# Each 128 by 512 product issued as two products of 256 columns with the same stationary tile

### What is the reference?

```python
N, C = 4096, 128                               # x: (N, C), evecs = adj: (N, N), float32
x_spec = jnp.einsum('nk,nc->kc', evecs, x)     # phase 1
coefs = jnp.exp(-evals * t_eff)[:, None]
out = jnp.einsum('nk,kc->nc', evecs, coefs * x_spec)   # phase 2
return _layernorm(x + out, axis=-1)
```

### What was edited?

Every product is issued as two, one for each half of the columns of the piece and of the bank. Both name the same stationary tile. Only the first half of the first product of a bank carries the start flag; the semaphores are raised by the second half. The transposes and the warm-up products are as they were.

```diff
+            def halves_product(acc, side, part, start, stop):
+
+                for j in range(2):
+                    half = slice(j * HALF, (j + 1) * HALF)
+                    mm = nc.tensor.matmul(acc[:, half], side, part[:, half], start=start and j == 0, stop=stop,
+                                          skip_group_check=True)
+                return mm
+
             def hi_products(u, h):
...
-                    nc.tensor.matmul(acc, side_hi[:, tile], part, start=k == 0, stop=False)
+                    halves_product(acc, side_hi[:, tile], part, k == 0, False)
...
-                    mm = nc.tensor.matmul(acc, side_lo[:, tile], part, start=False, stop=False)
+                    mm = halves_product(acc, side_lo[:, tile], part, False, False)
...
             def lo_products(u, h):
...
-                    mm = nc.tensor.matmul(acc, side_hi[:, k * C:(k + 1) * C], a_lo[:, u % SPLIT, i * W:(i + 1) * W],
-                                          start=False, stop=k == TILES - 1)
+                    mm = halves_product(acc, side_hi[:, k * C:(k + 1) * C], a_lo[:, u % SPLIT, i * W:(i + 1) * W],
+                                        False, k == TILES - 1)
```

### Where does the old version spend its time?

How to read it: one execution, slowest core, us unless ns; L and a number is a source line. 1 busy time by engine, 2 the same in 40 slices (tenths; PEclk the granted TensorE clock), 3 DMA queues, 4 the chain that set the end, 5 groups by cost and what they waited for, 6 DMA issues and landing times.

```text
span 371.7 us, 4356 instructions
## 1 busy us (share of the span) xinstructions
PE 362.5 (98%) x1616; PEld 297.4 (80%) x1616; DVE 330.8 (89%) x316; ACT 271.0 (73%) x222; POOL 0.7 (0%) x6
## 2 busy tenths in 40 slices
PE   8899999999999999999999999999999999999993
PEld 6687788878888888888888888888888888888882
DVE  4898889899889987999989998999999899998973
ACT  4887778787688767889977777767767767667641
POOL 0000000000000000000000000000000000000000
PEclk9999999999999999999999999999999999999997
DMA  7999999999999999999999999999999999999700
GB/s 251 415 410 410 423 421 407 425 421 421 419 423 419 421 421 421 413 380 427 420 420 403 416 351 397 402 331 428 353 419 413 362 423 361 424 345 397 314 2 28
DMA packets 23637, 140.82 MB, mean 379 GB/s; under 512 B 2880, under 2 KB 3392, under 8 KB 8768
## 3 DMA queue, kind: packets, MB, share of 16 engines
q1 hardware_dynamic: 23616, 140.54, 94.2%
HBM read 138.43 MB, written 2.10 MB: 378 GB/s over the span
## 4 chain that ended last, share of the span: by engine, by line
PE 87%; DMA 7%; SPq 2%; DVE 1%; ACT 1%; issue 1%; ACTq 0%
PE ps_acc L479 28%; PE ps_acc L490 28%; PE ps_acc L482 28%; DMA raw<-in_a_wide 7%; PE ps_turn L458 2%; SPq L213 2%; DVE a_lo L319 1%; ACT a_hi L241 1%; SPq L183 0%; DVE stat L356 0%; DVE x_lo L311 0%; ACT rows L275 0%; PE ps_turn L467 0%; DVE sums L351 0%; ACTq L39 0%
## 5 line engine op out<-in xcount | busy, mean ns | idle before, releaser
L319 DVE TENSOR_TENSOR a_lo<-raw,a_hi 128x2048 fp32r<-128x2048 f32 (+2 forms) x162 | 293.7, 1839 | 29.5 <-ACT a_hi L241 27.5
L241 ACT ACTIVATE a_hi<-raw 128x2048 fp32r<-128x2048 f32 (+2 forms) x162 | 250.2, 1559 | 72.0 <-PE ps_acc L482 42.2
L479 PE MATMUL ps_acc<-a_hi,x_hi 128*128 128x512 f32 x256 | 101.3, 396 | 2.5 <-ACT a_hi L241 2.4
L479 PE MATMUL ps_acc<-a_hi,y_hi 128*128 128x512 f32 x256 | 100.4, 392 | 0.0
L482 PE MATMUL ps_acc<-a_hi,x_lo 128*128 128x512 f32 x256 | 100.1, 391 | 0.0
L482 PE MATMUL ps_acc<-a_hi,y_lo 128*128 128x512 f32 x256 | 99.7, 389 | 0.0
L490 PE MATMUL ps_acc<-a_lo,x_hi 128*128 128x512 f32 x256 | 69.1, 390 | 0.0
L490 PE MATMUL ps_acc<-a_lo,y_hi 128*128 128x512 f32 x256 | 68.5, 389 | 0.0
L479 PEld LDWEIGHTS ps_acc<-a_hi,x_hi 128*128 128x128 f32 x256 | 48.2, 188 | 15.0 <-issue 3.2
L490 PEld LDWEIGHTS ps_acc<-a_lo,x_hi 128*128 128x128 f32 x256 | 47.8, 188 | 10.7 <-DVE a_lo L319 0.7
L490 PEld LDWEIGHTS ps_acc<-a_lo,y_hi 128*128 128x128 f32 x256 | 48.1, 188 | 10.1
(11 more groups left out here) (27 smaller groups left out, 35.5 us busy)
## 6 DMA issues: line engine op xcount, KB each, us to landing
raw<-in_a_rows SPq DMA_DIRECT2D x64, 1024.0 KB, 8.7
raw<-in_a_wide SPq DMA_DIRECT2D x36, 1024.0 KB, 12.1
raw<-in_a_cols SPq DMA_DIRECT2D x16, 1024.0 KB, 10.1
raw<-in_a_wide SPq DMA_DIRECT2D x22, 512.0 KB, 12.4
x_raw<-in_x_turned SPq DMA_DIRECT2D x4, 512.0 KB, 10.4
out<-rows SPq DMA_DIRECT2D x7, 256.0 KB, 8.3
raw<-in_a_wide SPq DMA_DIRECT2D x4, 256.0 KB, 3.6
x_raw<-in_x SPq DMA_DIRECT2D x2, 512.0 KB, 12.7
```

Source lines behind the costliest of these rows:

```text
L241: nc.scalar.activation(a_hi[:, u % SPLIT, span(u, h)], raw[:, u % RAW, span(u, h)], ACT.Copy)\
L319: nc.vector.tensor_tensor(a_lo[:, u % SPLIT, span(u, h)], raw[:, u % RAW, span(u, h)], a_hi[:, u % SPLIT, span(u, h)].bitcast(F32), ALU.su ...
L479: nc.tensor.matmul(acc, side_hi[:, tile], part, start=k == 0, stop=False)
```

### How long did it take before?

| | |
|---|---|
| time, median of 3 (lowest to highest) | 373.62 us (373.5 to 374.0) |
| profiled execution, its own time | 373.44 us |
| its span; mean granted TensorE clock | 371.7 us; 0.995 of full speed |
| PE busy | 362.5 us (98%), 1616 instructions |
| PEld busy | 297.4 us (80%), 1616 instructions |
| DVE busy | 330.8 us (89%) |
| ACT busy | 271.0 us (73%) |
| DMA | 140.82 MB, mean 379 GB/s |

### Faster or slower?

Change in run time: +5.2%.

| | before | after |
|---|---|---|
| time, median of 4 | 373.56 us (373.05 to 374.0) | 392.58 us (392.11 to 394.94) |
| ratio | | 1.0516 (95%: 1.0498 to 1.0534) |
| profiled execution; its span | 373.44; 371.7 us | 392.81; 391.0 us |
| PE busy | 362.5 us, x1616 | 382.2 us, x3152 |
| PEld busy | 297.4 us, x1616 | 380.8 us, x3152 |

The page after, with the chain that ended last by engine and line, and two groups: what answers to the earlier trace rows.

A forecast was written before the change was run, and what follows sets the result against it. The prediction took the kernel to be bound by the rate at which TensorE takes products. It added 21 us for 1536 more products to 373.6 us, giving 394.6, so 395 us, range 376 to 410.

The forecast's parts named there:

- TensorE bounds the kernel, and a cost per product shows whole: On TensorE: PE is on 87% of the last-ending chain, so a product's gain or loss shows almost whole in the time.
- The gap of 13.7 ns is paid per product and not per column: Between TensorE products: 0.227 us spacing less 0.213 us stream is a cost per instruction; 1536 x 0.0137 = 21 us.
- The rival by which the gap goes with the columns: On TensorE: 14 ns go with columns streamed, each half 0.1135 us, load hidden, 374 us; chance of within 0.2%: 0.12.
- It is the change of weights that costs this: Between TensorE products: the 0.0137 us beyond the stream of 512 columns was taken for the change of weights.
- The load hides behind 256 columns, with at most a few ns sticking out: TensorE weight load: ready after 0.11 us, just fits behind a half's 0.107 us, at most a few ns over.
- the slow rival with 602 us: TensorE weight load holds the spare weights for 0.188 us: 229 us more, 602 us; no chance of its own given.
- The cost is one constant: On TensorE: each of 1536 added products pays the same 0.0137 us, 21 us in all.

### Why the prediction of 395 us, with 376 to 410, was right, and which step was too simple

The main cause of the measured 392.6 us: every fp32r product keeps TensorE some 13 ns longer than its columns stream, and there are 1536 more of them. Whole products started 0.227 us apart (0.213 of stream), halves 0.120 us (0.107 of stream). One added product cost 12.8 ns, 19.7 us for all. The same kernels in bf16 paid 2.5 ns per added product, with 0.217 and 0.110 us from start to start. So neither the columns nor the number of instructions as such is the cause, but what an fp32r product adds to each.

**TensorE bounds the kernel, and a cost per product shows whole.** Right. PE was 87% of the chain that ended last, and 96% after the change; the span grew by 19.3 us.

**The gap of 13.7 ns is paid per product and not per column.** Right in its kind for a uniform row of products, and 7% too large: 12.8 ns measured, which makes 1.4 of the 2.4 us by which the forecast was high. A part the forecast had not counted works against the cost: the kernel before waited for transfers in phase 1, and nearly 2 us of that went away by difference, while a short fall of the clock gave back 1.5 us in the profiled execution. The rival by which the gap goes with the columns, halves at 0.1135 us and 374 us in all, fell by the 0.120 us measured.

**It is the change of weights that costs this.** Shown only in part. The cost is tied to fp32r, since bf16 has it at 2.5 ns, with a weight load per product there too. That it is the hand-over of the weights was not isolated, because no kernel here issued an fp32r product without a load of its own.

**The load hides behind 256 columns, with at most a few ns sticking out.** Right. With 128 columns moved instead, products stood 0.112 us apart and the kernel took 705.9 us; with 72 of the 128 stationary columns loaded it was 0.065 us and 426.1 us. So there the load sets the pace, and it is ready 0.112 us after the last, inside the 0.120 us of a half, though 5 ns longer than the half's stream of 0.107 us. How much of the 13 ns those 5 are is not isolated: with the load cut to 72 columns the halves came 3 ns closer, but whole products moved 4 ns apart. A load of 0.188 us, as its record reads, was the slow rival with 602 us. It fell: of the record, 0.188 - 0.112 = 0.076 us do not keep the next load away.

**The cost is one constant.** This step was wrong, and it did not show in the total. With only one of the three kinds of product halved the kernel took 384.2 us, 21 ns per added product instead of 12: the whole products between halves took 0.238 us and not 0.227. With whole products and only 72 stationary columns the kernel took 379.4 us, 5.7 us more than with 128. With halves and 72 columns it took 383.2 us, 9.4 us less than with 128. So the time behind the stream moves with the pattern of loads and streams, from 10 ns (0.117 us against 0.107) to some 25 (0.238 against 0.213). What sets it inside the array is open. The forecast of the full change was good because a uniform row of halves happens to pay the same 13 ns as a uniform row of whole products, and nothing in the prediction's rows could tell that: this part was luck. A third of the cost for a third of the change would have given 379.9 us, 4.3 us below the measured time.

The Trainium skill, page "TensorE: Matmul & The Clock Gate", section "Wait — 56ns, not 53.3ns?", gives a start-to-start time of the columns at 2.4 GHz plus about 2.5 ns once the clock is full. The bf16 runs agree, with 0.217 and 0.110 us; for fp32r the 0.227 and 0.120 us decide.

### What carries over to other kernels?

Where fp32r products bound a kernel, give each product as many columns as the bank holds: a split into halves costs 13 ns per added product here, and a split into quarters falls off a cliff, since the load of 128 columns then sets the pace at 0.112 us (705.9 us in all). Read the cost per product from the distance between starts, not from the durations, which read 389 and 283 ns for 227 and 120. And don't carry a spacing read in one pattern to a mixed one: try the mixed one.

### What did the runs show of the hardware that was not expected?

- At half clock the fp32r gap of the halves is gone. In the stretch of lower clock near 13 us the halves after the change started as follows:

```profile
12.13 0.63 PE L478 MATMUL ps_acc<-a_hi,x_lo 128*128 128x256 f32 x2
12.56 0.63 PE L478 MATMUL ps_acc<-a_hi,x_hi 128*128 128x256 f32 x2
12.99 0.63 PE L478 MATMUL ps_acc<-a_hi,x_lo 128*128 128x256 f32 x2
13.41 1.91 PE L478 MATMUL ps_acc<-a_lo,x_hi 128*128 128x256 f32 x8
```

Four halves take 0.86 us, 0.215 us each, and 256 columns at 1.2 GHz are 0.213 us. So these 13 ns showed at full clock only.

- At half clock something beside the stream can still hold a product. With four quarters of 128 columns and 72 stationary columns the stretch of lower clock near 13 us shows:

```profile
12.71 0.68 PE L480 MATMUL ps_acc<-a_hi,x_lo 128*72 128x128 f32 x4
13.19 0.68 PE L480 MATMUL ps_acc<-a_hi,x_hi 128*72 128x128 f32 x4
```

Four quarters take 0.48 us, 0.120 us each, and 128 columns at 1.2 GHz are 0.107 us. At full clock the load set the pace there, at 0.065 us; that it is the load again, slowed with the clock, is not shown.

- A shorter weight load made whole products slower: 72 instead of 128 stationary columns, 379.4 against 373.8 us, though the load of 128 had been hidden.
- Halving one product in three raised the spacing of products that were not touched, from 0.227 to 0.238 us between halves and to 0.230 us in a row of their own.
